# Adding x to the projected tile at the front of VectorE's step, ahead of M and the score, in place of behind them

### What is the reference?

```python
h = x @ Wn.T + bn
e = edge_attr @ We.T + be
a = leaky_relu(sum((h[src] + e) * attn), 0.01)      # one score for each edge
a = exp(a - segment_max(a, dst)[dst])
a = a / (segment_sum(a, dst)[dst] + 1e-16)
out = segment_sum(h[src] * a, dst)                  # 50000 x 256
y = x + relu(out)
result = (y - mean(y)) / sqrt(var(y) + 1e-5)        # by row
```

### Which lines change?

In VectorE's step t the call `add_up(t - 1)` now stands behind the work on the edge counts and ahead of `weights` (M), `scores` and the parts of the softmax. Before, it stood behind all three. Nothing else is changed: no operation, no buffer, no semaphore, and no order on another engine.

```diff
                             place_edges(m)
                         if slot == HAS_SLOT:
                             mark_nodes(m)
+                    if 0 <= t - 1 < NT:
+                        add_up(t - 1)
                     for g in range(made_to(t - 1), made_to(t)):
                         weights(g)
                     scores(range(scored_to(t - 1), scored_to(t)))
...
                         if t in steps_of:
                             softmax(steps_of.index(t), name)
-                    if 0 <= t - 1 < NT:
-                        add_up(t - 1)
                     if t in SUMS_AT:
                         group_sums(SUMS_AT.index(t))
                     if t in SQUARE_AT:
```

### What does the profiler show before the change?

One profiled execution on the slowest core, in us unless ns is written; L12 is line 12 of the kernel. 1 busy time (PEld: TensorE's weight loads), 2 busy tenths in 40 slices (PEclk: granted clock), 3 DMA queues, 4 the chain that ended last, 5 costly groups with the idle time before them and its releaser, 6 DMA issues.

```text
span 665.9 us, 12330 instructions
## 1 busy us (share of the span) xinstructions
PE 582.5 (87%) x3105; PEld 515.9 (77%) x3105; DVE 600.5 (90%) x2528; ACT 509.3 (76%) x1164; POOL 418.9 (63%) x370
## 2 busy tenths in 40 slices
PE   1589339899989989999999999999999999999990
PEld 1478228777878878788888879997998898899990
DVE  1599559999899999999999999999999999999874
ACT  3642015479879878799889879998998998999994
POOL 4257477777877868867877888786778780111102
PEclk9855559999999999999999999999999999999996
DMA  8978488236867867777768767887886886666647
GB/s 250 369 242 293 63 253 265 66 111 216 259 208 226 264 204 222 229 240 236 238 209 256 236 214 239 259 250 209 257 259 206 253 247 197 204 201 197 191 157 234
DMA packets 137264, 148.61 MB, mean 223 GB/s; under 512 B 13928, under 2 KB 125695, under 8 KB 137194
## 3 DMA queue, kind: packets, MB, share of 16 engines
q1 hardware_dynamic: 117070, 119.09, 57.2%
q0 software_dynamic: 15536, 26.45, 14.3%
q10 hardware_dynamic: 4588, 2.28, 1.2%
HBM read 111.51 MB, written 56.41 MB: 252 GB/s over the span
## 4 chain that ended last, share of the span: by engine, by line
DVE 43%; PE 28%; POOL 12%; issue 9%; DMA 4%; SPq 2%; ACT 1%; POOLq 0%; DVEq 0%
PE R L1070 18%; PE A L1060 9%; DVE junk L1165 8%; POOL G L745 8%; DVE X L1433 8%; DVE stats L1439 8%; DVE M L1391 6%; POOL rstd L774 4%; DVE X L1152 2%; DVE ea_own L1152 1%; DMA c_lin<-c_out 1%; SPq L595 1%; DMA dsw<-ds_table,win_i 1%; DVE rdenom L1373 1%; DVE edges_at L1410 1%
## 5 line engine op out<-in xcount | busy, mean ns | idle before, releaser
L1070 PE MATMUL R<-WT,AT 128*128 128x256 f32 x1564 | 405.0, 386 | 11.2 <-ACT AT L901 10.7
L745 POOL DMA_INDIRECT G<-in_x,srcidx x313 | 329.9, 1054 | 103.9 <-issue 84.1
L1070 PEld LDWEIGHTS R<-WT,AT 128*128 128x128 f32 x1564 | 275.0, 191 | 47.3 <-ACT AT L901 20.0
L910 ACT ACTIVATE R<-bn_all,has_col 128x256 f32<-128x256 f32 x391 | 186.8, 478 | 56.5 <-DVE X L1433 53.6
L916 ACT ACTIVATE X<-X,nmr,rstd 128x256 f32<-128x256 f32 x379 | 221.4, 587 | 4.1 <-DVE nmr L1474 4.1
L1060 PE MATMUL A<-M,G 128*128 128x160 f32 x1252 | 223.0, 301 | 0.7 <-DVE M L1391 0.7
L1060 PEld LDWEIGHTS A<-M,G 128*128 128x128 f32 x1252 | 205.7, 192 | 17.1 <-DVE M L1391 0.8
L1433 DVE SCALAR_TENSOR_TENSOR X<-R,X 128x256 f32<-128x256 f32 x391 | 160.7, 411 | 11.0 <-PE R L1070 10.8
L1439 DVE BATCH_NORM_STATS2 stats<-X 128x6 f32<-128x256 f32 x391 | 161.3, 412 | 0.0
L901 ACT COPY AT<-A 128x320 f32<-128x320 f32 x313 | 129.5, 414 | 23.7 <-PE A L1060 16.0
L774 POOL TENSOR_TENSOR rstd<-var_e,power 128x16 f32<-128x16 f32 (+2 forms) x26 | 74.3, 2858 | 107.8 <-DVE var_e L1468 104.9
(11 more groups left out here) (151 smaller groups left out, 264.6 us busy)
## 6 DMA issues: line engine op xcount, KB each, us to landing
X<-in_x SPq DMA_DIRECT2D x97, 512.0 KB, 5.5
out<-X SPq DMA_DIRECT2D x97, 512.0 KB, 3.6
X<-in_edge_attr SPq DMA_DIRECT2D x21, 320.0 KB, 7.2
ea_own<-in_edge_attr SPq DMA_DIRECT2D x18, 320.0 KB, 6.6
G<-in_x,srcidx POOLq DMA_INDIRECT x313, 4.3
ds_table<-in_dst ACTq DMA_DIRECT2D x1, 1552.0 KB
ds_table<-in_src SPq DMA_DIRECT2D x1, 1552.0 KB
c_table<-c_lin SPq DMA_DIRECT2D x1, 1296.0 KB
```

The lines of the kernel that those rows point to most:

```text
L745: pool.indirect_dma_start(G[:, g % RG, :], None, x, bass.IndirectOffsetOnAxis(ap=srcidx[:, g:g + 1], axis=0), bounds_check=N - 1, oob_is_e ...
L910: act.activation(projected(t), bn_all[:, :], ACT.Copy, scale=has_col[:, t:t + 1])\
L1070: mm = pe.matmul(projected(t), AT[:, c, at:at + P], WT[:, c, :], start=False, stop=(c == KC - 1), skip_group_check=True)
```

### What were the times without the change?

| | before |
|---|---|
| time, median of 3 runs | 666.29 us (666.23 to 667.44) |
| the profiled execution | 667.58 us, span 665.9 us |
| TensorE (PE) busy | 582.5 us, 87% |
| VectorE (DVE) busy | 600.5 us, 90% |
| ScalarE (ACT) busy | 509.3 us, 76% |
| GpSimd (POOL) busy | 418.9 us, 63% |
| chain that ended last | DVE 43%, PE 28%, POOL 12%, issue 9%, DMA 4% |
| X added (line 1433) | 391 times, 160.7 us busy, 411 ns each |
| M made (line 1391) | 313 times, 110.3 us busy, 353 ns each |

### Faster or slower?

The edit hardly moved the run time (+0.44%).

The changed kernel takes 669.57 us (668.8 to 670.34, six runs) against 666.36 us of the kernel before (666.21 to 667.44, six runs beside it): a ratio of 1.0044, with a 95% interval of 1.0032 to 1.0057. It is 3.2 us slower. Run again later it took 669.38 us against 667.39 of before, a ratio of 1.0029 (1.0017 to 1.0041), so the loss is 2 to 3 us and comes back.

A forecast was written before the change was run, and what follows sets the result against it. The prediction took VectorE to bound most of the loop and TensorE its end. Its terms summed as 666.3 - 0.6 + 0.5, that is 666.2 us, 8 times in 10 between 663.4 and 668.8.

The forecast's parts named there:

- no change as the likeliest case: Whole kernel: time within 0.2% of before, chance 0.52; faster by over 0.2% 0.27, slower by over 0.2% 0.21.
- M and the score as filling for a wait: VectorE's step: X now stands before work that could fill a wait for TensorE; VectorE waited only 1.6 us in 450.
- the shift at the start: Loop start and where TensorE takes over: X's earlier place shifts the time by up to 0.6 us either way.
- X comes at the same rate: VectorE's loop: same work between Xs, so nothing speeds up; at most 0.63 us idle could return from 200 to 300 us.
- The shorter wait of ScalarE for X: ScalarE, before seeding R: waits 40.2 us for X, merely waiting for a full VectorE, so earlier X speeds nothing up.
- M's lead of three steps: VectorE's M ahead of its use: starting about 0.4 us later takes that from the lead without a wait.
- the bursts of the softmax ahead of X: TensorE-bound stretch: bursts no longer stand between M and X; one or two us could return; faster by over 0.2%: 0.27.
- The rival that was priced: TensorE at batch turns: alpha one X later, 11 times 0.41 us, would make 670.8 us; slower by over 0.2%: 0.21.

### Why was the prediction wrong?

**What it said.** 666.2 us, between 663.4 and 668.8, with no change as the likeliest case. The time was 669.57 us, 3.2 us slower and above the range.

**Main cause.** M, the weight matrix that VectorE makes for each span, is held up more by the gathers of GpSimd when it stands directly behind X (x added to the projected tile), and VectorE, which is busy for 99.4 us of the 100 from 200 to 300 us, pays for it. A kernel with the gathers of spans 64 to 312 left out shows how much. From tile 40 to tile 300, where it runs none, all its Ms together hold VectorE for 55.2 us in the old order and 56.1 us in the changed one; with the gathers they hold it for 57.0 and for 59.7 and 59.5 us (the changed kernel was profiled twice). So the gathers cost M 1.8 us in the old order and 3.5 us in the changed one, 1.7 us more. The whole stretch turns with it: with gathers the changed order is 1.4 and 1.3 us longer than the old one, and without them 0.4 us shorter. Over the whole kernel the changed order then costs 0.7 us (658.06 against 657.38, four runs each, with ranges that overlap) in place of 2 to 3. What X gives back by its new place is there with gathers and without: it holds VectorE for 2.0 and 1.7 us less. The 0.9 us by which M is longer without any gather is not explained.

The hold is seen in single steps. Where a gather ended 0.45 to 0.55 us after M began, M held VectorE for 0.43 us in place of 0.27. An M made from two tensors, in place of one tensor and two scalars, held VectorE for its ordinary 0.29 us there. The Trainium skill, "SBUF — State Buffer", section "Who interferes with whom", says that VectorE and GpSimd share a pair of SBUF ports as an exclusive lock, that `tensor_scalar` can take it in a two-port mode, and that an instruction with two SBUF inputs stands only against GpSimd's reads. That fits which form was held (0.43 us) and which was not (0.29 us). The same section says that whichever of the two issues first has the pair for its whole instruction. The traces differ from that: an M that began inside a gather which ended 0.55 to 0.70 us later was not held (it held VectorE for 0.26 and 0.27 us, the medians of the old and the changed order). So what exactly holds M is not shown. Why the place behind X meets the ends of gathers more often (41 and 33 Ms of 0.38 us or more between tiles 0 and 300, before 21) is not settled either. The two kernels with M made from two tensors can't be used for the size of the loss: with them the changed order was 1.4 us below the old one, but with 3.0 us less of waits for GpSimd's root, which nothing explains.

**The second part: the start of the loop.** The prediction said that VectorE gives up M and the score as filling for a wait, and priced the shift at the start at up to 0.6 us. The mechanism was right, and its size is known only roughly. With the wait for the projected tile moved to the front and X left in its place, the kernel took 1.0 us more (ratio 1.0015, 1.0005 to 1.0024). From VectorE's first M to tile 0 the changed kernel took 6.56 and 6.97 us in two profiled executions, before 6.61, and with most gathers left out 7.55 against 6.70: between nothing and 0.9 us.

**The step that failed.** "Between one X and the next VectorE still does one M, one score and one set of statistics, so X comes at the same rate." It counts instructions and takes the duration of each as fixed. M's depends on what GpSimd does at that moment, and where M stands in the step changes how often they meet: the mean M took 362 ns in place of 353, and what the gathers cost all Ms between tiles 40 and 300 grew by 1.7 us. The sum had no term for it. The prediction named GpSimd nowhere, though it was running something for 76 us of the 100 from 200 to 300 us.

**What held.** The shorter wait of ScalarE for X (40.2 to 24.8 us from 150 to 600 us) brought nothing, since VectorE was full. M's lead of three steps was enough: TensorE's matmuls waited 0.8 us in all for it, before 0.7. With X moved ahead of the parts of the softmax alone, behind M and the score, the kernel took 666.08 us against 666.75 (ratio 0.9995, 0.9986 to 1.0003), so the way to a faster kernel that the prediction named, the bursts of the softmax ahead of X, brought nothing that can be measured.

**The rival that was priced.** That alpha, the last part of the softmax, comes one X later was to cost up to 4.5 us. TensorE's wait for alpha grew from 6.7 to 8.5 us between 150 and 600 us, but with the gathers left out alpha stands behind X as well, TensorE's wait for it grows from 5.9 to 7.3 us in the same stretch, and the stretch from tile 0 to tile 300 is not longer (423.36 against 424.34). It is not the main loss.

**What the two traces would have hidden.** With X put between M and the score, in place of ahead of both, the kernel took 666.04 us, 3.3 us less than the changed kernel on the same chip (669.38) and 1.4 us less than before (667.39). There M and the score are parted by X, which reads PSUM; the mean gather is 1029 ns in place of 1053, and VectorE's waits for GpSimd's root are 4.7 us in place of 7.9. That these go together is measured; that the one causes the other is not shown.

**What stays open.** How the 2 to 3 us divide is known to about 1 us only, the difference between two profiled executions of the same kernel (435.31 and 434.16 us from tile 0 to tile 300). And the gain of the order with X between M and the score has no shown cause.

### What carries over to other kernels?

An exchange of independent instructions on a full engine is free only if their durations do not depend on the neighbours: look at what the other engines do at that moment, and at the scatter of the durations, not at the mean. When GpSimd issues gathers beside VectorE, it is worth trying an operation that reads PSUM between M and the score, two operations that read SBUF alone: here it took 1.4 us off. And a wait belongs behind the work that could fill it: with the wait alone moved ahead of M and the score, the kernel took 1.0 us more.

### What was not expected of the hardware?

- A gather that ends while M runs holds M until about its own end: M to the next instruction took 0.27 us without one, 0.31 us where the gather ended 0.30 to 0.45 us after M began and 0.43 us where it ended after 0.45 to 0.55 us (the changed kernel, tiles 0 to 300). Ends later than 0.55 us held nothing.
- Gathers are longer where M and the score stand back to back: 46 of 267 took over 1.1 us in the changed kernel, and 18 of 267 with X between the two.
- The same M with alpha as a second tensor took 367 ns in place of 353 and was not held by gathers, yet the kernel with it took 669.98 us against 666.75.
- X held VectorE for 2.0 us less from tile 40 to tile 300 (260 times) between the statistics and M than between the score and the statistics (85.1 us in place of 87.1), and for 1.7 us less with the gathers left out.
